# Another order for the steps of four engines in a four-layer graph network kernel

## Chip, cores and metric

The kernel runs on all 8 cores of one Trainium2 chip. Each core does 2 of the 16 batches and nothing passes between cores. The metric is the device time of the slowest core, in microseconds (us).

## The reference, cut to what matters

The input is `x` (16, 512, 128) and a sparse adjacency matrix `adj` (512, 512), about three edges in a row. Four layers follow one another, each with a layer norm and a relu ahead of it and a residual sum behind it.

```
h = relu(layernorm(x))                      # ahead of each layer
L0: h0 = h @ Wp + bp
    scores = lrelu(h0 @ a_src [:, None] + h0 @ a_dst [None, :], 0.2), masked where adj <= 0
    g = relu(layernorm((softmax(scores) * adj) @ h0) * gat_g + gat_b)
    z = ((1 + eps) * g + adj @ g) @ W1 + b1
    x += relu(relu(layernorm(z) * mlp_g + mlp_b) @ W2 + b2 + g)
L1: A = softmax over the edges of a row of e[running number of the edge]
    x += diag(A) * (h @ W[0]) + offdiag(A) @ (h @ W[1]) + bias
L2: L = I - D^-1/2 adj D^-1/2 ;  x += relu(h@W0 + L@h@W1 + (2 L L - I)@h@W2 + bias)
L3: h3 = h @ others ; att = softmax over axis 1 of masked lrelu(pair scores)
    x += att @ h3 + h @ self
```

The edges' running number in L1 needs a count along each row of `adj > 0` and a sum of the rows above. It depends on `adj` alone, as do the masks, the degrees and the matrix of L2. This preparation is woven into L0 of the two batches.

## The kernel before

A core holds a batch as four tiles of 128 nodes (T = 4). Each engine runs a list of named steps, `ORDER["pool"]`, `["act"]`, `["dve"]` and `["pe"]` (pool is GpSimd, act ScalarE, dve VectorE, pe TensorE). The function `run` walks the list: a name without a number is a step of the preparation (`prepare`), one with `.0` or `.1` is a step of that batch (`step`). An engine executes its list strictly in order. Steps wait for one another through semaphores, at the head of the step, so a step that has to wait holds everything behind it in its list. SyncE issues the large loads in the order x of batch 0, x of batch 1, `adj_n`, `bias`, `rows`, `adj_t`, `w`; this order and ScalarE's two loads are fixed outside the lists.

Steps that the prediction follows, with their lines in the profile:

- `x_stats`, `x_join`, `x_eps`, `x_shift`, `x_apply`: the first layer norm on VectorE (L759, L765, L769, L774, L780), its power of -1/2 on GpSimd (`s_root`, L364) and half of its tiles on ScalarE (L447). The letters s, g, f, m, n, p name the six layer norms; `heads_root.0` and `f_root.0` on GpSimd are the powers for g and f, and `heads_shift`, `mlp_shift`, `l1_shift` are on VectorE.
- `biases` (L561) waits for the load of the biases.
- `edges` (L573) makes `adj > 0`; `gat_mask` (L391, ScalarE) turns it into an additive mask, four instructions.
- `count` (L578): running edge counts, four scans of 512 elements. `edge_starts` on TensorE sums them over rows, `row_starts`, `row_counts`, `pick`, `number` (L597) go on from there.
- `scores` on VectorE (L806): the masked scores and their row maxima, four instructions, from what `score_rows` (L1141) leaves in PSUM. `score_src` (L799) copies the column part. `scores` on ScalarE (L470) is the leaky relu and `exp` (L476) the exponential; `negmax`, `negmax2` feed it. `weigh` is a transpose on TensorE (L1164) and a product with `adj_t` on VectorE (L823), `heads` (L1171) the product with the features, `heads_gain` (L850) and `heads_shift` (L862) the end of its layer norm, `gat_out` (L480, L481) and `gat_low` (L376, GpSimd) its split into two halves of 16 bits.
- `degrees` on ScalarE (L405) sums the rows of `adj_n`; `deg_diag` (L318), `lap_scale` (L434), `deg_row` (L438), `lap0`/`lap1` (L342), `lap_eye` (L347), `lap_high` (L441), `lap_low0`/`lap_low1` (L352) make the matrix of L2.
- `gin_high` (L400, ScalarE), `gin_low0`/`gin_low1` (L323, GpSimd), `gin_diag`, `gin_fix`: the matrix of the sum in L0.
- `edge_max` (L641), `edge_exp` (L411), `edge_scale`, `edge_turn`, `edge_high` (L416), `edge_low` (L727), `att_0` to `att_3` (L1088, L1090, read by L421): the matrix of L1.
- `mlp_apply` (L458), `mlp_turn` (L489), `mlp_out` (L878) end L0. `l1_turn` is L1128, `off` L1119 to L1123, `l1_out` L1113 and L904. `l2_turn` begins L2 on TensorE.

Of the kernel before, what the change touches and what calls it, by code (L numbers as in the profile page):

```python
# [37 lines left out]
        s_root.0 s_root.1 gin_diag layer_weights gin_low0 gin_low1 heads_root.0 degrees  # L38
        gin_fix deg_diag gat_low.0 heads_root.1 gat_low.1 f_root.0 lap0 f_root.1 lap1 m_root.0 lap_eye m_root.1
        lap_low0 lap_low1 n_root.0 n_root.1 p_root.0 p_root.1""".split(),  # L40
    "act": """
        x_apply.0 x_apply.1 gin_eye x_turn.0 gat_mask x_turn.1 scores.0 gin_high project.0 exp.0 scores.1
        project.1 exp.1 degrees gin_diag gat_out.0 edge_exp gin.0 gat_out.1 lap_scale deg_row gin.1 edge_high
        mlp_apply.0 att_0 mlp_turn.0 att_1 mlp_apply.1 att_2 mlp_turn.1 att_3 l1_apply.0 l1_high.0 att_own
        lap_high off.0 l1_apply.1 l1_high.1 off.1 l2_apply.0 l2_high.0 l2_turn.0 lap.0 u_high.0 l2_apply.1
# [1293 lines left out]
```

## Time and profile before

| | before |
|---|---|
| median of 3 runs | 123.65 us (123.38 to 124.56) |
| the profiled execution's own time | 123.79 us |
| its span, slowest core (core 1) | 121.7 us |
| spans of the 8 cores | 119.4 to 121.7 us |
| TensorE busy | 101.1 us, 83% of the span |
| VectorE busy | 92.9 us, 76% |
| ScalarE busy | 63.7 us, 52% |
| GpSimd busy | 39.9 us, 33% |

### The profile page before, as it was taken

Reading aid. Unit: us, or ns where it says so; the run is one execution under the profiler, and the core shown is the slowest. Engines: PE = TensorE matmul, PEld = TensorE weight load, DVE = VectorE, ACT = ScalarE, POOL = GpSimd, SP = SyncE. Lnnn points to the kernel's source line nnn. Section 1 sums busy time; section 2 is a strip of 40 time slices with the busy share of each in tenths; the row PEclk is TensorE's granted clock in tenths of the full one; section 3 lists DMA queues with packets and bytes.
Section 4 is the critical chain, followed back from the end, with each engine's and each line's share of the span. In section 5 each row is a group of like instructions: output and inputs, shape, how many; then the busy total and the mean of one; then the engine's idle time right before and its main releaser. Section 6 shows DMA issues by size and latency. Waiting matters only on the chain.

```text
span 121.7 us, 2051 instructions; the slowest of 8 cores (119.4 to 121.7 us)
## 1 busy us (share of the span) xinstructions
PE 101.1 (83%) x697; PEld 74.2 (61%) x697; DVE 92.9 (76%) x323; ACT 63.7 (52%) x139; POOL 39.9 (33%) x45
## 2 busy tenths in 40 slices
PE   4957889998999489992979890899999995986990
PEld 1233759596979334562767470347796893965980
DVE  0088999999999999999696969984347146669861
ACT  4007916739996147944788852217144214558520
POOL 7333083292016542374837079030300030200000
PEclk9995555569999967999599999769999999999999
DMA  1998910000000000000000000000000000000004
GB/s 43 190 325 256 328 45 5 3 0 0 0 3 0 0 0 0 8 0 0 0 0 0 0 0 0 5 0 0 0 5 0 0 0 0 3 5 0 0 0 172
DMA packets 1459, 4.25 MB, mean 35 GB/s; under 512 B 293, under 2 KB 554, under 8 KB 1194
## 3 DMA queue, kind: packets, MB, share of 16 engines
q1 hardware_dynamic: 1162, 3.94, 10.4%
q10 hardware_dynamic: 288, 0.20, 0.6%
q8 instruction: 5, 0.08, 0.2%
q14 instruction: 4, 0.03, 0.1%
HBM read 3.61 MB, written 0.52 MB: 34 GB/s over the span
## 4 chain that ended last, share of the span: by engine, by line
PE 44%; DVE 29%; ACT 9%; issue 5%; POOL 5%; DMA 5%; POOLq 0%; ACTq 0%
PE bank L1113 9%; DMA x_all<-x 5%; PE bank L1119 4%; PE bank L1120 4%; PE bank L1123 4%; PE bank L1277 3%; PE bank L1171 3%; PE bank L1128 3%; DVE g_pt L780 3%; DVE count L578 3%; DVE m_rstd L774 3%; ACT s_e L476 2%; ACT gat_mask L391 2%; DVE f_rstd L774 2%; DVE g_pt L823 2%
## 5 line engine op out<-in xcount | busy, mean ns | idle before, releaser
L1113 PEld LDWEIGHTS bank<-w,s_e 128*128 128x128 f32 x80 | 10.1, 191 | 2.3 <-issue 1.3
L1113 PE MATMUL bank<-w,s_e 128*128 128x128 f32 x80 | 10.5, 277 | 0.6 <-DVE s_e L944 0.6
L1009 PE MATMUL bank<-ones 128*128 128x512 f16 x17 | 6.6, 562 | 1.6 <-POOL mhalf L287 1.6
L1171 PE MATMUL bank<-s_h,g_pt 128*128 128x128 f32 x64 | 7.6, 277 | 0.0
L1171 PEld LDWEIGHTS bank<-s_h,g_pt 128*128 128x128 f32 x64 | 7.3, 192 | 0.1
L1128 PE MATMUL bank<-ident,g_pt 128*128 128x128 f32 x24 | 3.8, 279 | 4.2 <-DVE g_pt L780 3.2
L364 POOL TENSOR_TENSOR p_rstd<-p_rstd,mhalf 128x4 f32<-128x4 f32 x2 | 2.0, 1007 | 14.8 <-DVE p_rstd L769 14.8
L924 DVE TENSOR_TENSOR s_e<-bank,s_e 128x512 f16<-128x512 f32 x2 | 1.4, 690 | 5.9 <-ACT s_e L510 5.9
L470 ACT ACTIVATE s_e<-s_t,s_s 128x512 f32<-128x512 f32 x8 | 5.1, 710 | 1.3 <-DVE s_s L806 1.3
L323 POOL TENSOR_TENSOR gin_t<-adj_t,gin_t 128x1024 f16<-128x1024 f32 x2 | 4.4, 2205 | 4.2 <-ACT gin_t L400 4.2
L1088 PE MATMUL bank<-edge_wt,one_hot 128*128 128x512 f16 x8 | 3.8, 473 | 2.3 <-DVE edge_wt L727 2.3
L759 DVE BATCH_NORM_STATS2 s_stats<-x_all 128x6 f32<-128x128 f32 x8 | 1.7, 279 | 5.2 <-DMA x_all<-x 5.2
L476 ACT ACTIVATE s_e<-s_e,s_s 128x512 f32<-128x512 f32 x8 | 5.7, 711 | 0.0
L578 DVE TENSOR_TENSOR_SCAN count<-edge 128x512 f16<-128x512 f16 x4 | 5.6, 1460 | 0.0
L774 DVE SCALAR_TENSOR_TENSOR f_rstd<-f_mv,f_rstd 128x4 f32<-128x4 f32 x2 | 4.6, 2300 | 1.2 <-POOL f_rstd L364 1.2
L1128 PEld LDWEIGHTS bank<-ident,g_pt 128*128 128x128 f32 x24 | 2.6, 142 | 4.7 <-DVE g_pt L780 4.0
L1119 PE MATMUL bank<-gin_t,s_e 128*128 128x512 f16 x8 | 3.6, 455 | 2.0 <-ACT s_e L480 2.0
L823 DVE TENSOR_TENSOR g_pt<-bank,adj_t 128x512 f32<-128x512 f32 x8 | 5.1, 685 | 0.1
L447 ACT ACTIVATE s_y<-x_all,s_rstd 128x128 f32<-128x128 f32 x4 | 1.7, 484 | 6.8 <-DVE s_rstd L774 6.8
L1164 PE MATMUL bank<-ident,s_e 128*128 128x128 f32 x32 | 4.7, 280 | 0.6 <-ACT s_e L476 0.2
L1277 PE MATMUL bank<-s_e,s_t 128*128 128x128 f32 x32 | 4.0, 279 | 1.3 <-DVE s_e L987 1.3
L364 POOL TENSOR_TENSOR n_rstd<-n_rstd,mhalf 128x4 f32<-128x4 f32 x2 | 2.0, 1006 | 9.4 <-DVE n_rstd L769 9.4
(274 smaller groups left out, 314.2 us busy)
## 6 DMA issues: line engine op xcount, KB each, us to landing
adj_n<-adj_rows SPq DMA_DIRECT2D x1, 1024.0 KB, 9.3
adj_t<-adj_cols SPq DMA_DIRECT2D x1, 1024.0 KB, 12.5
w<-weights SPq DMA_DIRECT2D x1, 576.0 KB, 13.1
x_all<-x SPq DMA_DIRECT2D x2, 256.0 KB, 5.8
out<-x_all SPq DMA_DIRECT2D x2, 256.0 KB, 2.0
w<-weights ACTq DMA_DIRECT2D x1, 192.0 KB, 6.4
rows<-vectors SPq DMA_DIRECT2D x1, 192.0 KB, 10.4
cols<-columns ACTq DMA_DIRECT2D x1, 4.0 KB, 5.7
```

The costliest lines, as they stand in the source:

```text
L470: act.activation(s_e[:, q, t], s_t[:, q, t], ACT.Prelu, bias=s_s[:, q, 0, t:t + 1], alpha=0.2).then_inc(S["s_lrelu"], 1)
L476: act.activation(s_e[:, q, t], s_e[:, q, t], ACT.Exp, bias=s_s[:, q, 4, t:t + 1], accum_out=s_s[:, q, 5, t:t + 1]).then_inc(S["s_exp"], 1)
L578: ins = dve.tensor_tensor_scan(count[:, t], edge[:, t], edge[:, t], 0.0, ALU.add, ALU.max)
L774: dve.scalar_tensor_tensor(out=rstd[k][:, q, 2], in0=mv[k][:, q, :, 0], scalar=-1.0, in1=rstd[k][:, q, 1], op0=ALU.mult, op1=ALU.mult).the ...
L823: dve.tensor_tensor(g_pt[:, q, :, t * P:(t + 1) * P], tiled(weigh_bank[q][t][:]), adj_t[:, :, t * P:(t + 1) * P], ALU.mult).then_inc(S["g_ ...
L1009: pe.matmul(prep0[:], ones16[:], ones16[:].unsqueeze(1).broadcast_to([P, T, P]), start=True, stop=True)
L1113: ins = pe.matmul(b[:, c], f[:, c], m, start=(first and t == 0), stop=(last and t == T - 1))
L1119: pe.matmul(b[:], h[:, 0, t], m[:, 0, t], start=(t == 0), stop=False)
L1120: pe.matmul(b[:], h[:, 0, t], m[:, 1, t], start=False, stop=False)
L1128: ins = pe.transpose(b[:, t * P:(t + 1) * P], src[:, t], ident[:])
L1171: ins = pe.matmul(bank_a[q][:, t * P:(t + 1) * P], g_pt[:, q, j, t * P:(t + 1) * P], s_h1[:, q, j], start=(j == 0), stop=(j == T - 1))
L1277: pe.matmul(bank_b[q][:, c], p_e[:, q, j, c], p_g[:, q, j], start=False, stop=False)
```

## The change

Only the four lists are rewritten. The same steps stand in them (26 on GpSimd, 61 on ScalarE, 159 on VectorE, 70 on TensorE); each step issues the same instructions and waits for the same semaphores, and the loads are as before. All lists in full:

```diff
 ORDER = {
     "pool": """
-        s_root.0 s_root.1 gin_diag layer_weights gin_low0 gin_low1 heads_root.0 degrees
-        gin_fix deg_diag gat_low.0 heads_root.1 gat_low.1 f_root.0 lap0 f_root.1 lap1 m_root.0 lap_eye m_root.1
-        lap_low0 lap_low1 n_root.0 n_root.1 p_root.0 p_root.1""".split(),
+        s_root.0 s_root.1 degrees deg_diag gin_low0 gin_diag gin_low1 layer_weights heads_root.0 gin_fix
+        gat_low.0 heads_root.1 gat_low.1 f_root.0 lap0 f_root.1 lap1 lap_eye m_root.0 m_root.1 lap_low0 lap_low1
+        n_root.0 n_root.1 p_root.0 p_root.1""".split(),
     "act": """
-        x_apply.0 x_apply.1 gin_eye x_turn.0 gat_mask x_turn.1 scores.0 gin_high project.0 exp.0 scores.1
-        project.1 exp.1 degrees gin_diag gat_out.0 edge_exp gin.0 gat_out.1 lap_scale deg_row gin.1 edge_high
-        mlp_apply.0 att_0 mlp_turn.0 att_1 mlp_apply.1 att_2 mlp_turn.1 att_3 l1_apply.0 l1_high.0 att_own
-        lap_high off.0 l1_apply.1 l1_high.1 off.1 l2_apply.0 l2_high.0 l2_turn.0 lap.0 u_high.0 l2_apply.1
-        l2_high.1 l2_turn.1 lap.1 u_high.1 l3_apply.0 l3_turn.0 pair_rows.0 l3_apply.1 l3_turn.1 pair_cols.0
+        x_apply.0 degrees x_turn.0 x_apply.1 gat_mask gin_eye x_turn.1 gin_high scores.0 project.0 exp.0
+        scores.1 project.1 gin_diag exp.1 lap_scale gat_out.0 edge_exp gin.0 gat_out.1 gin.1 edge_high deg_row
+        mlp_apply.0 att_0 att_1 mlp_turn.0 att_2 mlp_apply.1 att_3 mlp_turn.1 l1_apply.0 l1_high.0 att_own
+        lap_high l1_apply.1 off.0 l1_high.1 off.1 l2_apply.0 l2_high.0 l2_turn.0 lap.0 u_high.0 l2_apply.1
+        l2_high.1 l2_turn.1 lap.1 u_high.1 l3_apply.0 l3_turn.0 pair_rows.0 pair_cols.0 l3_apply.1 l3_turn.1
         pair_rows.1 pair_cols.1 pair_exp.0 pair_exp.1 late_high.0 late_high.1""".split(),
     "dve": """
-        x_stats.0 own_share x_join.0 x_eps.0 x_stats.1 x_join.1 x_eps.1 x_apply.0 x_shift.0 x_shift.1 x_apply.1
-        score_weights biases edges bias_low count score_src.0 scores.0 column_counts row_starts row_counts
-        negmax.0 pick row_ends score_src.1 empty_rows pair_weights negmax2.0 pick_ends late_0 scores.1 late_1
-        weigh.0 negmax.1 late_2 edge_args negmax2.1 number recip.0 edge_max heads_stats.0 recip2.0 late_3
-        heads_join.0 late_4 first_col heads_var.0 edge_max2 heads_eps.0 weigh.1 heads_gain.0 heads_root.0
-        recip.1 heads_shift.0 one_hot heads_stats.1 recip2.1 heads_join.1 edge_negmax heads_var.1 late_from
-        heads_eps.1 heads_gain.1 heads_root.1 heads_shift.1 edge_sum late_from2 edge_sum2 edge_recip late_edges
-        edge_recip2 mlp_stats.0 edge_scale late_w_high mlp_join.0 late_w_low mlp_eps.0 late_diag mlp_shift.0
-        edge_low mlp_stats.1 mlp_join.1 mlp_eps.1 pair_masks mlp_shift.1 mlp_out.0 l1_stats.0 l1_join.0 l1_eps.0
-        l1_shift.0 l1_apply.0 att_own mlp_out.1 l1_stats.1 l1_low.0 l1_join.1 own.0 l1_eps.1 l1_shift.1
-        l1_apply.1 l1_out.0 late_none l2_stats.0 l1_low.1 l2_join.0 l2_eps.0 own.1 column_none l2_shift.0
-        l2_apply.0 late_mask l1_out.1 l2_low.0 l2_stats.1 l2_join.1 l2_eps.1 u_low.0 l2_apply.1 l2_shift.1
-        l2_low.1 l2_out.0 l3_stats.0 l3_join.0 u_low.1 l3_eps.0 l3_apply.0 l3_shift.0 l2_out.1 l3_stats.1
-        l3_join.1 l3_eps.1 l3_shift.1 l3_apply.1 pair_lrelu.0 pair_mask.0 pair_late.0 pair_late2.0 pair_max.0
-        pair_negmax.0 pair_lrelu.1 pair_late.1 pair_mask.1 pair_late2.1 pair_max.1 pair_sum.0 pair_negmax.1
-        pair_sum2.0 pair_recip.0 pair_sum.1 pair_scale.0 late_feats.0 pair_sum2.1 pair_recip.1 pair_scale.1
-        late_feats.1 late_low.0 late_low.1 l3_out.0 l3_out.1""".split(),
+        x_stats.0 own_share x_join.0 x_eps.0 x_stats.1 x_join.1 biases x_eps.1 x_shift.0 x_apply.0 score_weights
+        bias_low x_shift.1 edges x_apply.1 scores.0 count row_starts score_src.0 row_counts negmax.0 row_ends
+        pick late_0 negmax2.0 number scores.1 score_src.1 weigh.0 recip.0 negmax.1 late_1 empty_rows pick_ends
+        negmax2.1 late_2 heads_stats.0 recip2.0 column_counts heads_join.0 pair_weights heads_var.0 edge_args
+        heads_eps.0 weigh.1 heads_root.0 heads_gain.0 late_from late_3 heads_shift.0 late_4 edge_max recip.1
+        edge_max2 recip2.1 edge_negmax heads_stats.1 heads_join.1 first_col heads_var.1 one_hot heads_eps.1
+        late_from2 heads_gain.1 edge_sum heads_root.1 edge_sum2 heads_shift.1 late_edges edge_recip edge_recip2
+        mlp_stats.0 mlp_join.0 edge_scale late_w_high late_w_low mlp_eps.0 late_diag mlp_shift.0 edge_low
+        mlp_stats.1 mlp_join.1 mlp_eps.1 late_none column_none mlp_shift.1 mlp_out.0 l1_stats.0 l1_join.0
+        l1_eps.0 att_own l1_shift.0 l1_apply.0 mlp_out.1 l1_stats.1 l1_join.1 l1_eps.1 l1_low.0 own.0 l1_shift.1
+        l1_apply.1 own.1 l1_out.0 l2_stats.0 l2_join.0 l1_low.1 l2_eps.0 l2_shift.0 l2_apply.0 l2_low.0 l1_out.1
+        pair_masks l2_stats.1 l2_join.1 l2_eps.1 u_low.0 l2_apply.1 l2_shift.1 l2_low.1 l2_out.0 l3_stats.0
+        l3_join.0 l3_eps.0 u_low.1 l3_shift.0 l3_apply.0 late_mask l2_out.1 l3_stats.1 l3_join.1 l3_eps.1
+        l3_shift.1 pair_late.0 l3_apply.1 pair_lrelu.0 pair_mask.0 pair_late2.0 pair_max.0 pair_negmax.0
+        pair_lrelu.1 pair_late.1 pair_mask.1 pair_late2.1 pair_sum.0 pair_max.1 pair_sum2.0 pair_negmax.1
+        pair_recip.0 pair_scale.0 late_feats.0 pair_sum.1 pair_sum2.1 pair_recip.1 pair_scale.1 late_feats.1
+        late_low.0 late_low.1 l3_out.0 l3_out.1""".split(),
     "pe": """
-        score_weights warm_up x_turn.0 score_cols.0 score_rows.0 x_turn.1 edge_starts pair_weights score_cols.1
-        score_rows.1 project.0 project.1 weigh.0 heads.0 picked weigh.1 heads.1 gin.0 d_spread mlp_in.0 gin.1
-        edge_turn mlp_base.0 mlp_in.1 att_0 mlp_turn.0 att_1 mlp_out.0 att_2 mlp_turn.1 att_3 mlp_base.1
-        mlp_out.1 l1_turn.0 own_spread off.0 l1_base.0 l1_out.0 l1_turn.1 off.1 l1_base.1 l1_out.1 l2_turn.0
+        score_weights x_turn.0 warm_up score_rows.0 pair_weights x_turn.1 score_cols.0 edge_starts score_rows.1
+        score_cols.1 project.0 project.1 weigh.0 heads.0 weigh.1 picked heads.1 gin.0 d_spread mlp_in.0
+        mlp_base.0 gin.1 edge_turn mlp_in.1 att_0 mlp_turn.0 att_1 att_2 mlp_out.0 att_3 mlp_turn.1 mlp_base.1
+        mlp_out.1 l1_turn.0 own_spread off.0 l1_base.0 l1_turn.1 l1_out.0 off.1 l1_base.1 l1_out.1 l2_turn.0
         lap.0 u_base.0 u.0 l2_base.0 l2_out.0 l2_turn.1 lap.1 u_base.1 u.1 l2_base.1 l2_out.1 l3_turn.0
-        pair_rows.0 pair_feats.0 pair_cols.0 l3_turn.1 l3_self.0 pair_rows.1 pair_cols.1 l3_self.1 pair_feats.1
+        pair_rows.0 pair_cols.0 pair_feats.0 l3_turn.1 l3_self.0 pair_rows.1 pair_cols.1 pair_feats.1 l3_self.1
         l3_early.0 l3_late.0 l3_early.1 l3_late_low.0 l3_late.1 l3_late_low.1""".split(),
 }
```

## Rows read from the trace of the kernel before

**Rows 1.** The chain that ended last: start, length in us, what.

```profile
53.87 2.30 DVE f_rstd L774
71.94 2.08 DVE m_rstd L774
74.02 2.41 DVE g_pt L780 x2
```

**Rows 2.** VectorE in order of time, slowest core (start, busy, line, idle before).

```profile
12.82 5.59 DVE L578 TENSOR_TENSOR_SCAN count<-edge 128x512 f16<-128x512 f16 x4
...
33.15 0.26 DVE L641 CUSTOM_DVE_ANT_0 edge_w<-pick_neg,rows 128x128 f32<-128x128 f32 x1
...
40.29 1.88 DVE L862 SCALAR_TENSOR_TENSOR s_t<-g_y,g_rstd,rows 128x128 f32<-128x128 f32 x4
```

**Rows 3.** VectorE in order of time on core 7, then on core 3.

```profile
9.95 0.21 DVE L561 TENSOR_SCALAR bias_hl<-bias 5x128 f16<-5x128 f32 x1 [1.21 <-DMA bias<-biases]
10.55 0.21 DVE L561 TENSOR_SCALAR bias_hl<-bias 5x128 f16<-5x128 f32 x1 [0.55 <-DMA bias<-biases]
```

**Rows 4.** The loads, slowest core: KB each, us from issue to landing; SyncE's issue of adj_n.

```profile
adj_n<-adj_rows SPq DMA_DIRECT2D x1, 1024.0 KB, 9.3
1.69 0.42 SPq L260 DMA_DIRECT2D adj_n<-adj_rows  x1
```

**Rows 5.** ScalarE in order of time, slowest core.

```profile
9.80 1.66 ACT L447 ACTIVATE s_y<-x_all,s_rstd 128x128 f32<-128x128 f32 x4 [6.81 <-DVE s_rstd L774]
12.51 2.56 ACT L391 ACTIVATE gat_mask<-edge,least 128x512 f32<-128x512 f16 x4
35.47 0.62 ACT L405 ACTIVATE scratch<-adj_n 128x512 f16<-128x512 f32 x1
```

**Rows 6.** TensorE in order of time, slowest core.

```profile
8.55 1.90 PE L1009 MATMUL bank<-ones 128*128 128x512 f16 x6
14.39 2.05 PE L1141 MATMUL bank<-s_fT,score_w 128*128 128x512 f32 x2
30.36 3.74 PE L1171 MATMUL bank<-s_h,g_pt 128*128 128x128 f32 x32
77.66 0.59 PE L1119 MATMUL bank<-att_t,s_t 128*128 128x512 f16 x1
```

**Rows 7.** Busy time by stretch: PE, PEld, DVE, ACT, POOL (instructions), granted clock, DMA.

```profile
12.00:18.40 6.40, 5.01 (x30) 3.75 (x30) 6.34 (x7) 3.67 (x6) 2.77 (x2) 0.50 0.52 186
77.00:98.00 21.00, 20.90 (x160) 15.32 (x159) 11.11 (x50) 7.18 (x14) 2.01 (x2) 0.92 0.01 2
```

**Rows 8.** GpSimd in order of time, slowest core.

```profile
15.63 1.70 POOL L329 TENSOR_TENSOR gin_diag<-gin_eye,adj_t 128x512 f32<-128x512 f32 x1 [5.33 <-DMA adj_t<-adj_cols]
23.67 4.37 POOL L323 TENSOR_TENSOR gin_t<-adj_t,gin_t 128x1024 f16<-128x1024 f32 x2 [4.24 <-ACT gin_t L400]
53.81 2.33 POOL L342 TENSOR_TENSOR lap_f<-lap_s,deg_row 128x1024 f32<-128x1024 f32 x1
71.88 4.20 POOL L352 TENSOR_TENSOR lap_t<-lap_f,lap_t 128x1024 f16<-128x1024 f32 x2
```

**Rows 9.** The tile count: duration in ns, shortest, median and longest.

```profile
L578 DVE TENSOR_TENSOR_SCAN count<-edge x4: 1197/1211/2222, 12.8 to 16.2; 128x512 f16<-128x512 f16 x4
```

**Rows 10.** VectorE in order of time beside Rows 8.

```profile
23.88 2.09 DVE L648 TENSOR_SCALAR small<-small 128x4 f32<-128x4 f32 x1
25.88 0.68 DVE L806 CUSTOM_DVE_ANT_0 s_t<-bank,gat_mask 128x512 f32<-128x512 f32 x1
```

**Rows 11.** TensorE and VectorE in order of time, the tail.

```profile
76.47 0.66 PE L1128 MATMUL bank<-ident,g_pt 128*128 128x128 f32 x4 [3.18 <-DVE g_pt L780]
83.50 0.60 PE L1128 MATMUL bank<-ident,g_pt 128*128 128x128 f32 x4
111.98 0.15 DVE L976 TENSOR_TENSOR p_s<-p_s,late_cnt 128x4 f32<-128x4 f32 x1
```

## Prediction

> **What bounds the kernel now.** I read the chain of waits first, then each engine in order of time, then the busy time by stretch. The chain has two characters. From 9 us to about 56 us it lies almost wholly on VectorE: the reader is to see that VectorE's own rows there follow without a gap, so every idle moment put into that stretch comes out at its end. From 77 us on it lies on TensorE, which is busy 20.90 of 21.00 us [rows 7]; whatever brings the start of that block forward moves the end. Between the two stand three places where a tiny VectorE instruction takes over 2 us [rows 1]. They are all of one kind, and most of this case hangs on it.
>
> **The kind of stall.** `late_0` works on 128x4 elements and took 2.09 us; it ended when the first of GpSimd's two `gin_low` instructions, 2.2 us each, was through, and the row maxima right behind it, which read PSUM, ran at 0.68 us beside the second [rows 8, 10]. Likewise `mlp_shift.0` took 2.30 us beside `lap0` (2.33 us), and `l1_shift.1` and `l1_apply.1` 2.08 and 2.41 us beside the two `lap_low` [rows 1, 8]. It works the other way too: one of the four scans of `count` took 2.22 us instead of 1.21 while `gin_diag` ran [rows 8, 9]. So a VectorE instruction between SBUF tensors and a GpSimd tensor instruction take turns, whole instruction by whole instruction. The Trainium skill (SBUF — State Buffer, section "Who interferes with whom") states the same as an exclusive lock on a shared port pair, "Issue order, not op shape, decides who blocks". By that rule a change of a few tenths in a start is worth 0 or 2.2 us, which is why I keep cases below instead of one sum.
>
> **Part 1, up to the row maxima.** Before, VectorE had all of the first norm, the biases and `edges` behind it at 12.82, when `count` began [rows 2]. After, `biases` stands ahead of `x_eps.1`, `x_shift.0` and `x_apply.0`. It waits for a load that is issued right behind `adj_n`: cores 7 and 3 waited for it until 9.95 and 10.55 [rows 3], and on the slowest core `adj_n` itself landed at 1.69 + 9.3 = 10.99 [rows 4]. I take 10.7 there. Behind this wait are queued both batches' norms, so ScalarE's `x_apply.0`, which began at 9.80 [rows 5], begins at about 11.0. Two tiles at 0.4 us end it at 11.8; `degrees`, now ahead of `x_turn.0`, costs four times 0.62 [rows 5], to 14.3; `x_turn.0` 0.6, to 14.9; `x_apply.1` 0.8 and the first mask 0.64 (2.56 over four [rows 5]), to 16.3. TensorE has done `x_turn.0` at 12.9 and the six warm-up products by 14.8 (1.90 us [rows 6]), starts `score_rows.0` at 14.9 and needs 2.05 us at half clock [rows 6]; it was granted 0.50 there before and idles more now [rows 7]. So `scores.0` starts at about 17.1 with `count` behind it: VectorE has 17.1 - 12.8 = 4.3 us more idle time ahead of the same work. The moved row maxima themselves cost nothing, they were VectorE's work before too. Bounds: 3.4 if only the mask decides (full clock), 4.8 if the biases land with `adj_n` and the masks come 0.5 later.
>
> **Part 2, count to heads_shift.0.** The four scans, 1.1 us apart, now begin at 19.5. `gin_high` on ScalarE ends at about 22.1, so GpSimd's `gin_low0` (2.2), `gin_diag` (1.1), `gin_low1` (2.2) and `layer_weights` (1.2) all fall between 22 and 31, beside scans, the small counts and `pick`, which all work in SBUF. Before, only one of the `gin_low` met such an instruction. Holds after: 2.1 + 0.65 (only the part of `gin_diag` behind two reads of PSUM) + 2.2 + 1.2 = 6.15. Holds before: 1.0 in the scan, 2.0 at `late_0`, 0.9 beside `gin_fix` and 0.75 in `heads_shift.0`, whose four tiles took 1.88 us instead of 1.14 [rows 2, 9, 10], together 4.65 to 4.85. Net +1.3 (bounds -1.0, if `gin_low0` slips in beside PSUM work, and +1.5). `edge_max` (four times 0.22 between starts, 0.26 for the first by its own row [rows 2]) and four instructions of 0.07 move behind `heads_shift.0`: -1.2. `number` and `scores.1` now stand ahead of `weigh.0`, so `heads.0`, 3.74 us of products [rows 6], starts late and VectorE waits some 0.55 us for it ahead of `heads_stats.0`. Sum up to the end of `heads_shift.0`: 4.3 + 1.3 - 1.2 + 0.55 = +4.95, say 5.0. In exchange `lap_scale` goes into ScalarE's gap ahead of `gat_out.0` at no cost, as `exp.1` ends 4 us before `heads_shift.0` does.
>
> **Part 3, to mlp_shift.0.** The 1.2 us of edge work come back; 0.2 fewer of small sums. The two small holds beside `gat_low` recur. `lap0` is the open point: it now needs `deg_row` behind `edge_high`. From the end of `edge_scale` the way over `edge_turn` 0.5, `edge_high` 0.6 and `deg_row` 0.6 is 1.7 us; the way over `late_w`, `mlp_eps.0` and GpSimd's `f_root.0` is 0.35 + 1.4 = 1.75 us. `lap0` is therefore just ready when `f_root.0` ends and holds `mlp_shift.0` for 2.2 us, as before. Sum: +1.0, +6.0 in all.
>
> **Part 4, what is given back.** In S, the end of `mlp_shift.0` (56.17 before): ScalarE reads `att_0` and `att_1` before `mlp_turn.0`, which makes `mlp_out.0` 1.2 us later; `lap_eye`, now ahead of `m_root.0`, no longer holds `l1_shift.0`, which returns about that. So `l1_apply.0` ends at S + 11 in both. The gain is at `l1_apply.1`. Before, GpSimd began `lap_low0` at the very moment `m_root.1` ended, and both shift and apply were held; TensorE idled 3.18 us [rows 11] and came back to products of 512 columns that took 0.59 instead of 0.38 us [rows 6], so that `off.1` took 1.7 us more. After, `l1_eps.1` goes ahead of `l1_low.0` and `own.0`, so that `m_root.1` is through at S + 14.4, while `lap_high` ends only at S + 15.0; `l1_shift.1` runs free at S + 14.85 and `lap_low0` (4.20 us for both [rows 8]) catches the second of the two tiles of `l1_apply.1`. It ends at S + 17.3 instead of S + 20.2. Then TensorE: `l1_turn.1` 0.45, `l1_out.0` 0.9 (it now waits behind the turn), `off.1` 2.6 at full clock, 0.8 for `l1_low.1`, 2.0 for the rest: `l2_turn.0` at S + 24.1 against 83.50, S + 27.3 [rows 11]: -3.2 us. Bounds -4.3 (nothing caught) and -1.0 (both tiles caught). The L2 block is the same work at the same clock. In the tail two instructions of `pair_sum.1` (0.15 each [rows 11]) leave the way to `pair_scale.0`: -0.2. `late_mask` and `pair_masks` stand where VectorE waited for TensorE anyway; if that cover is gone they cost at most 1.1 and 0.6.
>
> **How the numbers follow.** 5.0 + 1.0 - 3.2 - 0.2 = +2.6 on the profiled execution's 123.79 gives 126.4; the median lies 0.14 below that execution: 126.2. No change cannot be told from about 1% either way, 122.4 to 124.9.
>
> Rivals:
> - `deg_row` comes after the end of `f_root.0` and `mlp_shift.0` runs free. For it: the margin is under 0.1 us. Against it: TensorE and ScalarE have nothing else queued there. 126.2 - 2.2 = 124.0, chance 0.20.
> - Both tiles of `l1_apply.1` are caught by the two `lap_low`. For it: VectorE need only be 0.3 us later than reckoned. 126.2 + 2.2 = 128.4, chance 0.12.
> - VectorE's delay is hidden: what bounds the front is the chain through `exp` and TensorE, and the idle time of 4.3 us costs nothing. Against it: no gap in VectorE's rows before. 123.7, chance 0.15.
> - The other side, faster. One mechanism: the exclusion between VectorE and GpSimd goes away. If GpSimd's long instructions fall beside `scores`, `weigh` and the statistics, which read PSUM, the holds at `lap0` (2.2), at `lap_low0` (1.1) and at one `gin_low` (2.1) are gone: 126.2 - 5.4 = 120.8. It decides in favour when VectorE's small SBUF instructions are issued before GpSimd's at each of the three. Chance 0.17.
> - The forecast, 126.2: chance 0.36.
>
> The range goes from 122.0, which takes in the hidden delay, the free `mlp_shift.0` and the lower bounds of parts 1 and 2, to 128.6, just over the second rival. Faster by over 1% is the faster rival, 0.17; within 1% are the hidden delay and most of the free shift, 0.26; the rest, 0.57, is slower.
>
> **What would show it.** On VectorE: `biases` ending near 10.8 and `scores.0` starting near 17 with an idle time before it; one scan of `count` of over 3 us; `heads_shift.0` ending near 47. `mlp_shift.0` of 2.3 us (forecast) or 0.15 (rival). `l1_apply.1` at some 2.4 us with `l1_shift.1` at 0.15, and no fall of the clock behind it. TensorE's block from `l2_turn.0` starts near 86. I am wrong if `scores.0` starts before 15.5, or if that block starts before 84.

## The result and the profile after

| | before | after |
|---|---|---|
| median | 123.75 us (4 runs beside those of after) | 126.78 us (4 runs, 126.02 to 126.86) |
| ratio | | 1.0238, interval 1.0182 to 1.0294 |
| the profiled execution's own time, its span | 123.79, 121.7 us | 126.02, 124.2 us |
| TensorE, VectorE busy | 101.1, 92.9 us | 97.3, 89.7 us |

The kernel became slower by 2.4%, 3.0 us; forecast were 2.6 us more than before. Both engines are busy for less time than before, in a longer span: the time came as idle time. The ratios leave runs with a disturbed core out; of the last kernel below this leaves one run of four, so it has no ratio.

The front, VectorE in order of time on the slowest core (core 3; start, busy time, line, what, and in brackets the idle time before it and what ended it):

```profile
9.93 0.21 DVE L561 TENSOR_SCALAR bias_hl<-bias 5x128 f16<-5x128 f32 x1 [1.54 <-DMA bias<-biases]
...
16.58 0.69 DVE L806 CUSTOM_DVE_ANT_0 s_t<-bank,gat_mask 128x512 f32<-128x512 f32 x1 [3.16 <-PE bank L1141]
...
19.03 7.46 DVE L578 TENSOR_TENSOR_SCAN count<-edge 128x512 f16<-128x512 f16 x4
27.01 0.16 DVE L588 TENSOR_SCALAR start<-bank 128x4 f16<-128x4 f32 x1 [0.52 <-PE bank L1055]
...
40.31 0.89 DVE L759 BATCH_NORM_STATS2 g_stats<-bank 128x6 f32<-128x128 f32 x4 [1.21 <-PE bank L1171]
...
45.88 1.14 DVE L862 SCALAR_TENSOR_TENSOR s_t<-g_y,g_rstd,rows 128x128 f32<-128x128 f32 x4
```

VectorE now waits for the biases, waits 3.16 us for the scores' products, and only then begins `count`, at 19.03 where it was 12.82 [rows 2]. `count` takes 7.46 us, not 5.59. `heads_shift.0` begins at 45.88; before it began at 40.29 and was itself held [rows 2], so its end moved from 42.17 to 47.02, by 4.85 us. From 12.82 us to that end VectorE was idle for 0.3 us before and for 5.8 us now.

What VectorE waits for hangs on the end of `count` in turn. In TensorE's list `edge_starts` (L1055), which reads `count`, stands ahead of `score_rows.1`, `score_cols.1` and `project.0`, and ScalarE's `exp.0` needs `project.0`. TensorE, and then the chain that ended last in the kernel after (start, length, what):

```profile
26.55 0.18 PE L1055 MATMUL bank<-count,tri 128*128 128x1 f16 x1 [7.54 <-DVE count L578]
```

```profile
19.11 7.39 DVE count L578 x4
...
26.97 1.92 PE bank L1141 x2
28.89 1.50 PE bank L1146 x8
...
30.83 1.72 PE bank L1113 x8
...
33.07 1.08 ACT s_e L476 x3
```

TensorE sat idle for 7.54 us until `count` was through. The chain of the kernel before takes the same way from 18.4 to 34.1 us. `count` ends 8.1 us later than before (26.49 against 18.41 [rows 2]), the exponentials start 6.2 us later (33.07 against 26.89); 1.7 us came back because the products of `pair_weights` (L1035 to L1038), which stood on this way before, now come earlier.

The tile `count` (ns: shortest, median, longest) and GpSimd's rows show what happened to the scans:

```profile
L578 DVE TENSOR_TENSOR_SCAN count<-edge x4: 1198/1716/3073, 19.0 to 24.3; 128x512 f16<-128x512 f16 x4
```

```profile
20.33 2.94 POOL L323 TENSOR_TENSOR gin_t<-adj_t,gin_t 128x1024 f16<-128x1024 f32 x1 [4.48 <-ACT gin_t L400]
23.24 2.17 POOL L329 TENSOR_TENSOR gin_diag<-gin_eye,adj_t 128x512 f32<-128x512 f32 x1
25.37 3.04 POOL L323 TENSOR_TENSOR gin_t<-adj_t,gin_t 128x1024 f16<-128x1024 f32 x1
...
59.39 2.35 POOL L342 TENSOR_TENSOR lap_f<-lap_s,deg_row 128x1024 f32<-128x1024 f32 x1 [0.25 <-ACT deg_row L438]
...
73.34 2.14 POOL L352 TENSOR_TENSOR lap_t<-lap_f,lap_t 128x1024 f16<-128x1024 f32 x1
```

Each side is longer by what it waited for the other: two of the four scans took 3.07 and 2.21 us instead of 1.2, `gin_low0` and `gin_low1` 2.94 and 3.04 us instead of some 2.2 [rows 8, 9]. Further back, VectorE and TensorE on the same core:

```profile
59.17 0.16 DVE L774 SCALAR_TENSOR_TENSOR f_rstd<-f_mv,f_rstd 128x4 f32<-128x4 f32 x1 [0.29 <-POOL f_rstd L364]
...
62.88 2.31 DVE L774 SCALAR_TENSOR_TENSOR f_rstd<-f_mv,f_rstd 128x4 f32<-128x4 f32 x1 [0.71 <-POOL f_rstd L364]
...
73.33 0.16 DVE L774 SCALAR_TENSOR_TENSOR m_rstd<-m_mv,m_rstd 128x4 f32<-128x4 f32 x1 [0.30 <-POOL m_rstd L364]
...
73.41 2.16 DVE L780 TENSOR_SCALAR g_pt<-x_all,m_mv,m_rstd 128x128 f32<-128x128 f32 x1
```

```profile
77.70 1.12 PE L1128 MATMUL bank<-ident,g_pt 128*128 128x128 f32 x4 [3.07 <-DVE g_pt L780]
86.08 0.60 PE L1128 MATMUL bank<-ident,g_pt 128*128 128x128 f32 x4
```

`mlp_shift.0` is free (0.16 us; 2.30 before [rows 1]): `deg_row` released `lap0` (L342) at 59.39, 0.22 us after it had started. `l1_shift.1` is free too, but both tiles of `l1_apply.1` are caught by the two `lap_low`, 4.24 us in all; before it was the shift and one tile [rows 1]. So TensorE idles 3.07 us ahead of `l1_turn.1`, which starts at 77.70 instead of 76.47 [rows 11], only 1.2 us later (2.3 us at the median of the eight cores). From there it is slower than forecast, as the busy time by stretch shows (in this order TensorE, its weight loads, VectorE, ScalarE, GpSimd, then granted clock, DMA share, GB/s):

```profile
77.70:79.70 2.00, 2.00 (x10) 2.00 (x11) 0.69 (x1) 0.61 (x1) 0.00 (x0) 0.50 0.00 0
79.70:85.70 6.00, 5.40 (x30) 3.34 (x30) 3.27 (x14) 1.36 (x3) 1.01 (x1) 0.88 0.00 0
```

For 2 us it was granted half of the full clock, and from `l1_turn.1` to `l2_turn.0` it needed 8.38 us where before it needed 7.03 [rows 11]. The clock is not what differs from before, though. The same stretch of 8 us in the kernel before, then in the kernel after:

```profile
76.40:84.40 8.00, 7.83 (x40) 4.65 (x41) 5.84 (x27) 2.89 (x6) 1.01 (x1) 0.79 0.01 2
```

```profile
77.70:85.70 8.00, 7.40 (x38) 5.34 (x39) 3.97 (x15) 1.97 (x4) 1.01 (x1) 0.79 0.00 0
```

Both were granted 0.79. At full clock this way took 5.34 us before (core 6) and 7.1 after (five cores), since `l1_out.0` now stands behind `l1_turn.1` and TensorE has nearly 1 us of idle time there: so the new order needs the full clock to be no slower here than before, and on the slowest core it did not have it. `l2_turn.0` starts 2.58 us later than before (2.6 at the median of the cores), and that is the delay of the end. Behind `heads_shift.0` all eight cores of a trace show the same holds. In the scans all eight cores of after were held, and before all but two (2 and 4). The slow return shows on cores 0 and 3 of after, and in part on core 2, while on the other five `l2_turn.0` started at 84.48 to 85.11.

### The profile page after: what moved, and what is told of

Read it like the earlier page. It is cut to its first block, busy times and chain, and to the rows that moved or that the text cites. A ratio compares the mean times of both kernels' runs of the same rounds, so it can differ in the third digit from the quotient of the medians.

```text
span 124.2 us, 2051 instructions; the slowest of 8 cores (122.8 to 124.2 us)
## 1 busy us (share of the span) xinstructions
PE 97.3 (78%) x697; PEld 72.0 (58%) x697; DVE 89.7 (72%) x323; ACT 63.0 (51%) x139; POOL 41.5 (33%) x45
## 4 chain that ended last, share of the span: by engine, by line
PE 35%; DVE 33%; issue 9%; ACT 8%; DMA 6%; POOL 5%; SPq 1%; POOLq 1%; ACTq 0%; DVEq 0%
PE bank L1113 8%; DMA bias<-biases 6%; DVE count L578 6%; DVE g_pt L780 4%; PE bank L1277 3%; PE bank L1128 3%; PE bank L1171 3%; PE bank L1141 3%; PE bank L1123 2%; ACT s_e L476 2%; PE bank L1009 2%; DVE s_t L806 2%; POOL lap_f L342 2%; DVE f_rstd L774 2%; DVE g_pt L823 2%
## 5 line engine op out<-in xcount | busy, mean ns | idle before, releaser
L1009 PE MATMUL bank<-ones 128*128 128x512 f16 x17 | 7.5, 622 | 1.6 <-POOL mhalf L287 1.6
L323 POOL TENSOR_TENSOR gin_t<-adj_t,gin_t 128x1024 f16<-128x1024 f32 x2 | 6.0, 2990 | 4.5 <-ACT gin_t L400 4.5
L578 DVE TENSOR_TENSOR_SCAN count<-edge 128x512 f16<-128x512 f16 x4 | 7.5, 1926 | 0.0
L806 DVE CUSTOM_DVE_ANT_0 s_t<-bank,gat_mask 128x512 f32<-128x512 f32 x8 | 5.0, 683 | 3.2 <-PE bank L1141 3.2
L371 POOL TENSOR_TENSOR g_rstd<-g_rstd,mhalf 128x4 f32<-128x4 f32 x2 | 2.0, 1014 | 15.0 <-DVE g_rstd L769 15.0
L1055 PE MATMUL bank<-count,tri 128*128 128x1 f16 x4 | 0.4, 170 | 7.5 <-DVE count L578 7.5
L1009 PEld LDWEIGHTS bank<-ones 128*128 128x128 f16 x17 | 2.4, 145 | 5.3 <-issue 3.6
```

Of the source, the lines that this page charges most:

```text
L323: pool.tensor_tensor(gin_t[:, 1, h], adj_t[:, h], gin_t[:, 0, h], ALU.subtract).then_inc(S["gin_low"], 1)
L578: ins = dve.tensor_tensor_scan(count[:, t], edge[:, t], edge[:, t], 0.0, ALU.add, ALU.max)
L806: dve.tensor_tensor_reduce(out=s_t[:, q, t], in0=bank_b[q][:], in1=gat_mask[:, t], scale=1.0, scalar=FLOAT_MIN, op0=ALU.add, op1=ALU.max, ...
L1009: pe.matmul(prep0[:], ones16[:], ones16[:].unsqueeze(1).broadcast_to([P, T, P]), start=True, stop=True)
```

## Experiments

All twelve change the order lists alone, so that the lines keep their numbers. Diffs show only the moved names. "Before" is always of the same chip and group of runs: 123.73 us for the first four, 124.09 for the next four, 123.70 for the two after, 124.09 for the last two.

| kernel | median us | ratio to before, interval |
|---|---|---|
| front as before, rest as after | 120.52 | 0.9763 (0.9713 to 0.9812) |
| front as after, rest as before | 130.02 | 1.0536 (1.0506 to 1.0566) |
| after, biases back | 125.31 | 1.0156 (1.0112 to 1.0200) |
| after, degrees into the idle time | 126.78 | 1.0268 (1.0241 to 1.0295) |
| after, count first | 123.88 | 1.0019 (0.9987 to 1.0052) |
| front as before, rest as after, lap_low later | 121.46 | 0.9781 (0.9692 to 0.9871) |
| after, deg_row earlier | 126.50 | 1.0209 (1.0100 to 1.0318) |
| after, biases, degrees and warm-up back | 123.44 | 0.9975 (0.9924 to 1.0025) |
| after, gin_high behind scores.0 | 124.12 | 1.0038 (0.9998 to 1.0078) |
| the eighth with count first | 122.58 | 0.9857 (0.9762 to 0.9953) |
| the eighth with gin_high behind scores.0 | 122.01 | 0.9880 (0.9817 to 0.9942) |
| both | 119.83 | none |

**1 and 2: the change cut in two, at the end of heads_shift.0.**

```diff
@@ first kernel: each list of before up to here, then the order of after @@
 "dve":  ... heads_gain.0 heads_root.0 recip.1 heads_shift.0 | edge_max2 ... (after)
 "act":  ... degrees gin_diag lap_scale | gat_out.0 edge_exp gin.0 ... (after)
@@ second kernel: the halves exchanged @@
```

Expected of the first and of the second:

> All four lists up to the end of the first batch's heads_shift as in the kernel before (lap_scale kept ahead of gat_out.0), everything behind as in the changed kernel. My theory (the front costs about 5 us, the rest gives some back): heads_shift.0 ends near 42.2 instead of 46.9 us, and the time is 122 to 123 us, below the kernel before. Rival A (the rest of the lists gives nothing, the front alone is the change): 123.7 us, as before. Rival B (the loss sits behind the front, in the later lists): over 125 us.

> The complement: lists up to heads_shift.0 as in the changed kernel, everything behind as before. My theory: 128 to 129 us, since the whole loss of the front is there and nothing is given back. Rival A: 126.8 us, as the changed kernel. Rival B: under 125 us.

Measured: 120.52 and 130.02 us. The parts add: the new front costs 6.26 us with the new rest (126.78 - 120.52) and 6.29 with the old (130.02 - 123.73), the new rest brings 3.2 us with either front. The first kernel beats both, by more than expected. `mlp_shift.0` is free there, while `l1_shift.1` and one tile of `l1_apply.1` are held, as before. VectorE of the first kernel in order of time:

```profile
53.80 0.16 DVE L774 SCALAR_TENSOR_TENSOR f_rstd<-f_mv,f_rstd 128x4 f32<-128x4 f32 x1 [0.30 <-POOL f_rstd L364]
...
68.04 2.09 DVE L774 SCALAR_TENSOR_TENSOR m_rstd<-m_mv,m_rstd 128x4 f32<-128x4 f32 x1 [0.30 <-POOL m_rstd L364]
...
70.05 2.48 DVE L780 TENSOR_SCALAR g_pt<-x_all,m_mv,m_rstd 128x128 f32<-128x128 f32 x2
```

**3 and 4: which step sets the start of the row maxima?**

```diff
@@ 3, "dve" @@
- ... x_join.1 biases x_eps.1 x_shift.0 x_apply.0 score_weights bias_low ...
+ ... x_join.1 x_eps.1 x_shift.0 x_apply.0 score_weights biases bias_low ...
@@ 4, "act" and "pool" @@
- x_apply.0 degrees x_turn.0 ... gin_high scores.0 ...
+ x_apply.0 x_turn.0 ... gin_high degrees scores.0 ...
- s_root.1 degrees deg_diag gin_low0 gin_diag gin_low1 layer_weights ...
+ s_root.1 gin_low0 gin_diag gin_low1 layer_weights degrees deg_diag ...
```

> The changed kernel with the step biases back behind score_weights, so that no step of the norms waits for that load. Prediction's reading (the load's landing starts the chain): x_apply.0 moves from 10.3 to about 8.4 us, but ScalarE's degrees then waits for adj_n until about 10.9 and holds x_turn.0 until 13.4, so the row maxima start at about 15.5 instead of 16.6 us and the time falls by about 1.1 us, to 125.7. Rival (degrees and the warm-up products decide, the biases are hidden): no change, 126.8.

> The changed kernel with degrees on ScalarE moved behind gin_high, where it idled 7 us, and GpSimd's degrees and deg_diag behind layer_weights. My reading of the changed kernel's trace: TensorE's warm-up products, now behind x_turn.0, end at 15.0 and decide score_rows.0, so the row maxima start at 16.5 as now and the time stays at 126.7. Prediction's reading (degrees holds x_turn.0 and so the row maxima): they start near 15.5 and the time is 125.7.

Measured: 125.31 and 126.78 us. TensorE of the fourth kernel, in order of time:

```profile
11.40 1.09 PE L1128 MATMUL bank<-ident,s_y 128*128 128x128 f32 x4 [3.85 <-ACT s_y L447]
12.28 2.77 PE L1009 MATMUL bank<-ones 128*128 128x512 f16 x6
14.84 1.74 PE L1141 MATMUL bank<-s_fT,score_w 128*128 128x512 f32 x2
```

Without `degrees`, ScalarE reads `x_turn.0` at 12.53 instead of 13.56, and nothing is gained: TensorE is in the warm-up products until 14.84, since they now stand behind `x_turn.0`, which waits for `x_apply.0`, which waits for the biases. With the biases back, that whole chain comes forward: the turn starts at 9.93, `scores.0` at 15.74 instead of 16.58, and now `degrees` does decide, by 0.19 us: TensorE waits that long for ScalarE's read of `x_turn.0`. The prediction had `degrees` and ScalarE as the longer way with the biases in front (products from 14.9, as measured, but for the wrong reason).

**5: the row maxima behind count again.**

```diff
@@ "dve" @@
- ... x_apply.1 scores.0 count row_starts score_src.0 ...
+ ... x_apply.1 count score_src.0 scores.0 row_starts ...
```

> The changed kernel with only the named swap undone: count first, then score_src.0 and scores.0. My theory (scores.0 has to wait for TensorE and ScalarE, and holding count behind it both idles VectorE 3.2 us and pushes the scans into GpSimd's gin_low0 and gin_diag, 3.0 us of holds): count runs from about 13.5 to 18 us unheld, heads_shift.0 ends near 42 instead of 46.9, time 121 to 122 us. Rival (the delay of x_apply, x_turn and the masks decides, whichever of the two goes first): at most 1 us of gain, 125.8 or more.

Measured: 123.88 us, a gain of 2.9 us and no difference left to before. VectorE in order of time:

```profile
13.10 5.36 DVE L578 TENSOR_TENSOR_SCAN count<-edge 128x512 f16<-128x512 f16 x4
...
38.88 0.89 DVE L759 BATCH_NORM_STATS2 g_stats<-bank 128x6 f32<-128x128 f32 x4 [3.45 <-PE bank L1171]
```

The edit moves `score_src.0` too, ahead of `row_starts`. The scans fill the time in which TensorE works towards the maxima, and end before `gin_low0` starts: maxima and scans are both through at 21.6 instead of 26.5. Of these 4.9 us 3.5 are lost again by `heads_shift.0` (44.45 against 45.88): the `gin_low` now hold the small counts and `pick` (L614 took 3.40 us), ScalarE waits 4.03 us for `negmax2` behind them, and VectorE 3.45 us for `heads.0` instead of 1.21. The other half of the gain comes from TensorE, which returned from the wait ahead of `l1_turn.1` at full clock (that turn took 0.66 us on all cores, and `l2_turn.0` started 7.10 us later, at 83.36; on core 3 it took 7.66). So the time lies between theory and rival, for a reason that neither had.

**6 and 7: are the later holds to be had cheaply?**

```diff
@@ 6, the first kernel with: @@
- "act": ... att_own lap_high l1_apply.1 off.0 l1_high.1 off.1 ...
+ "act": ... att_own l1_apply.1 off.0 l1_high.1 lap_high off.1 ...
- "dve": ... l2_join.0 l1_low.1 l2_eps.0 ...
+ "dve": ... l1_apply.1 own.1 l1_low.1 l1_out.0 ...
@@ 7, the kernel after with, on "act": @@
- ... gat_out.1 gin.1 edge_high deg_row mlp_apply.0 ...
+ ... gat_out.1 deg_row gin.1 edge_high mlp_apply.0 ...
```

> The kernel of the first experiment (front as before, rest as changed, 120.5 us) with lap_high on ScalarE behind l1_high.1, and l1_low.1 on VectorE right behind own.1. My theory (both lap_low run into the norm of the second batch and cost TensorE 3.2 us of idle time): l1_shift.1 and l1_apply.1 take 0.15 and 0.6 us, l1_turn.1 starts 3 us earlier, but the two lap_low then meet l2_eps.0, so 1 to 2.4 us are left: 118.1 to 119.5 us. Rival (TensorE is bound by something else there): 120.5.

> The changed kernel with deg_row on ScalarE ahead of gin.1, so that lap0 is ready when GpSimd's f_root.0 ends. This makes the case that the prediction took for the likeliest. Its reading: mlp_shift.0 takes 2.3 instead of 0.16 us and the time rises by about 2.2 us, to 129.0. Rival (the hold is absorbed further on, where the second mlp_shift is held today and would then run free): 126.8 to 127.5.

Measured: 121.46 us, no better than the first kernel (120.52), and 126.50, no slower than after as far as its interval (1.0100 to 1.0318) can tell. Both theories missed, for the same reason; the rival of the seventh, that the hold is absorbed further on, held, though at another place than it named. In the sixth kernel `l1_shift.1` and `l1_apply.1` are free, but GpSimd runs its list in order, and the next root stands behind the two `lap_low`. GpSimd, then VectorE:

```profile
72.58 4.21 POOL L352 TENSOR_TENSOR lap_t<-lap_f,lap_t 128x1024 f16<-128x1024 f32 x2 [3.99 <-ACT lap_t L441]
76.75 1.00 POOL L364 TENSOR_TENSOR n_rstd<-n_rstd,mhalf 128x4 f32<-128x4 f32 x1
```

```profile
68.70 0.60 DVE L780 TENSOR_SCALAR g_pt<-x_all,m_mv,m_rstd 128x128 f32<-128x128 f32 x2
...
77.79 0.16 DVE L774 SCALAR_TENSOR_TENSOR n_rstd<-n_mv,n_rstd 128x4 f32<-128x4 f32 x1 [3.05 <-POOL n_rstd L364]
```

The hold has become a wait of 3.05 us ahead of `l2_shift.0`. In the seventh, `lap0` catches `mlp_shift.0` as the prediction had it, and in exchange `l1_apply.1` is free. VectorE, then GpSimd:

```profile
59.34 2.30 DVE L774 SCALAR_TENSOR_TENSOR f_rstd<-f_mv,f_rstd 128x4 f32<-128x4 f32 x1 [0.30 <-POOL f_rstd L364]
...
76.92 0.59 DVE L780 TENSOR_SCALAR g_pt<-x_all,m_mv,m_rstd 128x128 f32<-128x128 f32 x2
```

```profile
75.43 1.38 POOL L364 TENSOR_TENSOR m_rstd<-m_rstd,mhalf 128x4 f32<-128x4 f32 x1 [2.91 <-DVE m_rstd L769]
77.34 4.26 POOL L352 TENSOR_TENSOR lap_t<-lap_f,lap_t 128x1024 f16<-128x1024 f32 x2 [0.54 <-ACT lap_t L441]
```

`lap_high` on ScalarE ended 0.5 us after the root, so `lap_low0` came too late to catch anything; in the kernel after it ended less than 0.1 us before the root (73.26 and 73.29), and `lap_low0` followed at once.

**8: the rest of the path to the maxima back, the maxima still ahead of count.**

```diff
@@ the edits of 3 and 4, and on "pe": @@
- score_weights x_turn.0 warm_up score_rows.0 ...
+ score_weights warm_up x_turn.0 score_rows.0 ...
```

> The changed kernel with biases back behind score_weights, ScalarE's degrees in its idle time behind gin_high (GpSimd's degrees and deg_diag behind layer_weights), and warm_up back ahead of x_turn.0; scores.0 stays ahead of count. My reading (three waits in parallel, each alone hidden by another): scores.0 starts near 13.5 instead of 16.6 us and the time is 123.7. Rival (adj_n's landing through edges and the masks is all there is to gain beyond biases alone): scores.0 near 15, time 125.

Measured: 123.44 us, 3.3 less than after. `scores.0` starts at 14.33 on the slowest core, `count` at 16.78, and it still takes 7.47 us. The size is the theory's, but not all of its cause: `l1_turn.1` starts at 76.08, 1.6 us sooner than in after, and 1.3 us are TensorE's return at full clock on this core (7.10 us to `l2_turn.0`; 7.65 to 8.4 on six others).

**9: the holds in the scans alone.**

```diff
@@ "act" @@
- ... x_turn.1 gin_high scores.0 project.0 ...
+ ... x_turn.1 scores.0 gin_high project.0 ...
```

> The order after, with one step of ScalarE moved: gin_high, the halving that releases GpSimd's two gin_low, behind the exponentials of scores.0 as in the kernel before, no longer ahead of them. Theory (two of the four scans of count are held by gin_low0 and gin_low1, 7.46 us instead of 4.7, and whatever delays count delays the end): count takes 4.6 to 5.4 us, the exponentials start some 2.2 to 2.7 us earlier, but gin_high's 1.9 us now stands between them and project.0, and the two gin_low meet one of the small instructions, number or pick (some 1 to 2 us): about 125.5 us, between 124.5 and 126. Rival (a hold is only moved: gin_low costs VectorE the same wherever it falls, and exp.0 comes no earlier): 126.8 us, within 0.4.

Measured: 124.12 us, 2.7 less than after, and below the range that I had given. The tile `count`, then GpSimd and VectorE in order of time:

```profile
L578 DVE TENSOR_TENSOR_SCAN count<-edge x4: 1198/1200/1221, 19.5 to 22.9; 128x512 f16<-128x512 f16 x4
```

```profile
29.44 2.13 POOL L323 TENSOR_TENSOR gin_t<-adj_t,gin_t 128x1024 f16<-128x1024 f32 x1 [13.25 <-ACT gin_t L400]
31.53 1.28 POOL L329 TENSOR_TENSOR gin_diag<-gin_eye,adj_t 128x512 f32<-128x512 f32 x1
32.76 2.15 POOL L323 TENSOR_TENSOR gin_t<-adj_t,gin_t 128x1024 f16<-128x1024 f32 x1
```

```profile
28.55 0.68 DVE L806 CUSTOM_DVE_ANT_0 s_t<-bank,gat_mask 128x512 f32<-128x512 f32 x1
...
32.36 2.67 DVE L823 TENSOR_TENSOR g_pt<-bank,adj_t 128x512 f32<-128x512 f32 x4 [2.38 <-PE bank L1164]
```

The scans took 4.57 us instead of 7.46, and the two `gin_low` fell beside row maxima, an idle time, and `weigh.0`, which read PSUM: they held nothing and were not held (2.13 and 2.15 us). I had expected them to meet small sums and to give back 1 to 2 us. So a hold is not only moved; it can vanish.

**10, 11, 12: do the parts of the front add?** Kernel 10 is kernel 8 with the edit of 5, kernel 11 is kernel 8 with the edit of 9, kernel 12 has all five edits.

```diff
@@ 12, "dve"; 10 has the same, 11 keeps "scores.0 count" @@
- ... x_apply.1 scores.0 count row_starts score_src.0 ...
+ ... x_apply.1 count score_src.0 scores.0 row_starts ...
@@ 11 and 12, "act" @@
- ... x_turn.1 gin_high degrees scores.0 project.0 ...
+ ... x_turn.1 degrees scores.0 gin_high project.0 ...
```

> The order after with four edits taken back: biases behind the norms, degrees behind gin_high, the warm-up products ahead of x_turn.0, and score_src.0 and scores.0 behind count. Theory (the two parts of the front add: the earlier row maxima are worth 3.3 us, count ahead of them 2.9 us): 126.8 - 3.3 - 2.9 = 120.6 us, between 120.0 and 121.4, and heads_shift.0 starts near 41.5. Rival (once count goes first, the wait for the biases lies beside the scans and is worth nothing more): that of count first alone, 123.9 us, heads_shift.0 near 44.5.

> The order after with biases behind the norms, degrees off x_turn.0's path, the warm-up products ahead of x_turn.0, and gin_high behind scores.0 on ScalarE; the first batch's maxima still ahead of count. Theory (the early start, worth 3.3 us, and the unheld scans, worth 2.7 us, add; the maxima ahead of count cost VectorE nothing but their place): 126.8 - 3.3 - 2.7 = 120.8 us, between 120.2 and 121.6, count 4.6 us, heads_shift.0 starting near 41.2. Rival (count behind the maxima costs something of its own, as VectorE waits for the maxima's products with nothing else queued): 122 us or more.

> As the kernel before it in this group, with score_src.0 and scores.0 behind count: the two differ only in whether the first batch's maxima stand ahead of the running edge counts. Theory (with the biases out of the way the scans fill the time in which TensorE works towards the maxima, 14.3 to about 18.8, so count first saves the idle time ahead of the maxima, 0.4 us to 2 us, unless the exponentials then wait): 119.5 to 120.8 us, at most 1 us below the other. Rival (the maxima's place is worth the 2.9 us that it was worth in the order after): 118 us.

Measured: 122.58, 122.01 and 119.83 us. The last is the median of 117.13, 119.2, 120.45 and 120.78; in the trace of the third, one core is 118.4 us long and the other seven 113.6 to 115.3. In the medians neither sum came out: 2.9 and 3.3 us gave 4.2 together, 2.7 and 3.3 gave 4.8, all three gave 7.0, not 8.9 (9.65 in the shortest run). Kernel 10 lies between its theory and its rival, kernel 11 at its rival's 122 us. At `l1_turn.1`, ahead of the place where the clock differs, the traces show why (start in us, and how much sooner than in after):

| kernel | after | 5 | 8 | 9 | 10 | 11 | 12 |
|---|---|---|---|---|---|---|---|
| `l1_turn.1`, slowest core | 77.70 | 76.26 | 76.08 | 75.29 | 73.57 | 74.31 | 72.08 |
| sooner by | | 1.4 | 1.6 | 2.4 | 4.1 | 3.4 | 5.6 |
| median of the eight cores | 77.7 | 75.8 | 73.9 | 75.2 | 71.3 | 71.7 | 68.8 |
| sooner by | | 1.9 | 3.8 | 2.5 | 6.4 | 6.0 | 8.9 |

At the median core the three single gains make 8.2 us, and kernel 12 has 8.9; the pairs make 5.7 and 6.3, and kernels 10 and 11 have 6.4 and 6.0. So the gains add within 0.7 us, and what hides it is the slowest core, which sets the time. In kernels 10, 11 and 12 it is the core on which TensorE's warm-up products began last (9.33, 9.13 and 11.21 us) and took 2.72 us, against 1.46 on most others; in kernel 12 TensorE had waited there for the load of `w` until 9.48. Behind `l1_turn.1` the full clock, 1.3 us, is in the gains of kernels 5 and 8 and not in that of kernel 12, whose slowest core needed 8.22 us to `l2_turn.0`. In kernel 10 GpSimd's steps came off the scans and fell on the small counts instead, seen on VectorE:

```profile
21.53 1.12 DVE L582 CAST small<-count 128x4 f32<-128x4 f16 x1
...
23.79 3.41 DVE L614 TENSOR_SCALAR ge<-krow,small 128x128 f32<-128x128 f32 x4
```

(1.31 us for L614 in the kernel after, 0.87 in kernel 11, where nothing ran beside it.) `heads_shift.0` starts at 41.77 all the same, as expected, yet only the profiled run (120.78 us) was near the theory; why the others took 122.3 us and more stays open.

Kernels 11 and 12 differ in the place of the first batch's maxima, and of `score_src.0`, which goes ahead of `row_starts` with them. By the medians kernel 12 is 2.2 us faster, but its median hangs on the longer core. At the median of the eight cores `count` starts 3.0 us sooner (12.6 against 15.6), `heads_shift.0` 3.0 (36.95 against 39.94) and `l1_turn.1` 3.0: the rival's 2.9, and not the theory's 1 at most. Of this 2.45 us are the four maxima themselves, which no longer stand ahead of `count`, whose end the way over TensorE to `exp.0` waits for. The rest is the wait ahead of them: on seven cores of kernel 11 it is 0.40 us, for ScalarE's mask, and 3.21 us, for TensorE, on the slowest. TensorE on that core, core 0, and then on core 3 (the six warm-up products, `x_turn.0`, `score_rows.0`):

```profile
9.13 2.72 PE L1009 MATMUL bank<-ones 128*128 128x512 f16 x6
11.65 1.06 PE L1128 MATMUL bank<-ident,s_y 128*128 128x128 f32 x4
13.49 2.05 PE L1141 MATMUL bank<-s_fT,score_w 128*128 128x512 f32 x2 [0.78 <-ACT s_fT L454]
```

```profile
8.36 1.46 PE L1009 MATMUL bank<-ones 128*128 128x512 f16 x6
9.85 0.63 PE L1128 MATMUL bank<-ident,s_y 128*128 128x128 f32 x4
11.26 1.10 PE L1141 MATMUL bank<-s_fT,score_w 128*128 128x512 f32 x2 [0.78 <-ACT s_fT L454]
```

The same products took twice as long on core 0. Its maxima began at 15.57 after 3.21 us of idle time, `count` at 18.02; on core 3 `count` began at 16.13. In kernel 12 `count` began at 13.88 on the slowest core, right behind `x_apply.1`; VectorE waited there for TensorE only ahead of `score_weights` (1.85 us, to 11.39). So the maxima ahead of `count` cost their own length on every core, and where TensorE is late they cost the wait for it as well. That `edge_starts` ahead of `project.0` is what makes `count` decide is read from the traces; no run here moves it.

## Why the prediction was right, and where it was not

The direction and the size were right (126.2 forecast, 126.78 measured), and the kind of stall carried much of it. That the size came out so well is in part luck, as errors cancelled within part 2 and between parts 3 and 4. The Trainium skill (SBUF — State Buffer, "Who interferes with whom") has the lock go by issue order, and the ninth kernel agrees: moving one instruction of ScalarE took 2.9 us out of the scans.

- **Part 1** forecast 17.1 for `scores.0`, measured 16.58; the wait for the biases ended at 9.93, not 10.7. The step that named `degrees` and the masks as the longer way failed: kernel 4 shows that `degrees` is hidden there, kernel 3 that the biases cost 1.5 us, kernel 8 that biases, `degrees` and the place of the warm-up products together cost 3.3. Of the two ways that meet at `score_rows.0` I had the sizes within 0.1 us of each other and picked the wrong one, which cost the sum next to nothing.
- **Part 2** forecast the end of `heads_shift.0` at 47.1, measured 47.02, by two errors that cancelled. The holds were to add 1.3 us; they add nothing: 2.9 us in the scans, 1.0 in `row_counts` and 0.4 in `pick` are 4.3, against some 4.6 before. One scan took 3.07 us, as said, and a second 2.21, but `gin_low1`, `layer_weights` and `pick` cost less than reckoned. The waits for TensorE were to add 0.55 us; they are 0.52, 0.83 and 1.21 us, 2.56 in all. The step that failed here is "the moved row maxima themselves cost nothing", and with it the reading that the chain lies almost wholly on VectorE: VectorE had no gaps, but the way from `count` over TensorE and ScalarE was as long as its own work, and the maxima lengthened it by 2.45 us. Kernel 9 puts the holds in the scans at 2.7 us of the end.
- **Part 3 failed at `mlp_shift.0`.** "`lap0` is therefore just ready when `f_root.0` ends" was decided by a margin that I gave as under 0.1 us: one more instruction on ScalarE, the step `gin.1` (L484, 0.60 us, from 57.67), stood ahead of `edge_high`, and `lap0` came 0.22 us too late to hold anything. My rival (0.20) was right on this step: -2.2 us.
- **Part 4 failed at `l1_apply.1`.** Forecast was one caught tile, with `lap_high` ending 0.6 us after the root; it ended just before the root and both tiles were caught (4.24 us, not 2.4), the second rival (0.12). The shift had come 0.85 us sooner than reckoned, so this step ended 1.0 us late, at S + 18.3. A second term failed behind it: I had TensorE back at full clock, 6.8 us from there to `l2_turn.0`; it took 8.4, 1.6 us more, 1.3 of them the half clock. Together +2.6 against -2.8 at S (59.33, forecast 62.2: the 2.2 of the hold and 0.6 in the edge work). So `l2_turn.0` came at 86.08, forecast 86.3.
- **What the prediction lacked** is that these two are coupled. I priced them as separate rivals, 124.0 and 128.4. A free `mlp_shift.0` lets VectorE, the second norm and ScalarE come sooner, so that the pair of `lap_low` finds another partner. Kernel 7 shows the mirror image: hold the first, and the second is free, at nearly the same time (126.50 against 126.78 us). That the hold errors cancelled was therefore not mere luck, but I had not foreseen it; that the slow clock made up the rest was luck.
- The rival of a hidden delay (123.7) is refuted by kernels 1 and 2: the front up to `heads_shift.0` costs 6.3 us in either company, and the rest gives back 3.2. Forecast were 5.0 and 2.4 (3.2 and 0.2 less the 1.0 of part 3), so here too two terms that were too small made up for each other in part. The faster rival would have needed `gin_low` beside `weigh` and the maxima; kernel 9 made just that, and it gave 2.7 us.

## What to carry to other kernels

Ahead of a long piece of work on the engine that bounds, put nothing that waits for another engine or a late load, if the long piece itself is ready: here the row maxima ahead of `count` cost 2.9 us in kernel 5 and 3.0 at the median core of kernel 12, though they are the same instructions. An engine without gaps does not make the order of its own work free: ask which other queue waits for the end of the piece that you delay. Where two engines exclude each other, place the long instruction of the one beside work of the other that reads PSUM; taking it off one victim alone finds the next one, or the step queued behind it. When two close races decide a forecast, follow the first one's outcome into the second before giving them chances.

## What the runs showed that I had not expected

- A held instruction delays its holder too. In the kernel after GpSimd's `gin_diag` took 2.17 us and `gin_low1` 3.04 between the scans; 1.28 and 2.15 us in kernel 9.
- Whether TensorE came back at full clock after the same wait of 3.07 us ahead of `l1_turn.1` was decided core by core and kernel by kernel: 7.10 us from there to `l2_turn.0` on many cores, 8.38 on the slowest of after, 8.17 on that of kernel 9; the slowest cores of kernels 5, 8 and 10 did come back at full clock. So up to 1.3 us of some of the differences between kernels above is of this kind.
- The same six warm-up products took 2.72 us on some cores and 1.46 on others of one execution: cores 0 and 3 of kernel 11, with a granted clock of 1.00 in the rows of both, and cores 0 and 2 of the kernel before, where the rows give 0.50 and 1.00. What decides it no run here shows.
- The best version is the last kernel, 119.83 us by its median; the best with an interval is the first, at 0.9763 of before.
